# Second linear of a feed-forward layer by pairs of row tiles, in seven integer products of 16 matmuls each

**Profiler page.** One profiled execution on the slowest core, in us unless ns is written; L12 is line 12 of the kernel. 1 busy time (PEld: TensorE's weight loads), 2 busy tenths in 40 slices (PEclk: granted clock), 3 DMA queues, 4 the chain that ended last, 5 costly groups with the idle time before them and its releaser, 6 DMA issues.

```text
span 1672.3 us, 25444 instructions; the slowest of 8 cores (1666.0 to 1672.3 us)
## 1 busy us (share of the span) xinstructions
PE 1593.8 (95%) x8340; PEld 761.4 (46%) x8340; DVE 812.1 (49%) x1868; ACT 667.2 (40%) x1144; POOL 123.0 (7%) x206
## 2 busy tenths in 40 slices
PE   6999889999999999599999999999999999999995
PEld 3444445545444454244444444444444444444442
DVE  1333334444445432355565555655556555565542
ACT  1445544534333234143433434334343343433431
POOL 3100000000000000001010010100101101010000
PEclk9999989999999999799999999999999999999997
DMA  9966337666254344202111121111211111111000
GB/s 149 216 181 187 121 123 209 200 189 193 77 183 146 127 156 177 89 26 76 39 51 64 38 76 39 49 65 39 75 40 46 69 39 69 45 41 49 14 26 26
DMA packets 53777, 159.79 MB, mean 96 GB/s; under 512 B 6352, under 2 KB 14544, under 8 KB 53648
## 3 DMA queue, kind: packets, MB, share of 16 engines
q1 hardware_dynamic: 29232, 79.77, 16.0%
q0 software_dynamic: 19808, 61.61, 12.6%
q10 hardware_dynamic: 4608, 16.78, 2.5%
HBM read 126.68 MB, written 41.94 MB: 101 GB/s over the span
## 4 chain that ended last, share of the span: by engine, by line
PE 90%; DMA 4%; DVE 2%; issue 2%; ACT 2%; ACTq 0%; SPq 0%; POOL 0%; DVEq 0%; POOLq 0%
PE pav L1224 27%; PE bank L1205 26%; PE pav L1143 13%; PE bank L1115 11%; PE bank L1099 5%; PE bank L1173 2%; PE bank L1076 1%; DMA med<-w1t 1%; PE bank L1197 1%; DMA med<-w2t 1%; DMA y1pre_h<-med 1%; PE bank L1087 1%; PE bank L1064 1%; PE pav L1228 1%; DMA big<-enc 0%
## 5 line engine op out<-in xcount | busy, mean ns | idle before, releaser
L1205 PE MATMUL bank<-big,med 128*128 128x512 fp8e4 x2048 | 478.6, 382 | 0.0
L1224 PE MATMUL pav<-big,med 128*128 128x512 fp8e4 x2048 | 453.7, 380 | 0.0
L747 ACT ACTIVATE big<-bank,stats 128x512 f32<-128x512 f32 x256 | 176.5, 691 | 556.5 <-PE bank L1205 549.3
L1224 PEld LDWEIGHTS pav<-big,med 128*128 128x128 bf16 x2048 | 199.6, 98 | 235.6 <-issue 2.0
L1205 PEld LDWEIGHTS bank<-big,med 128*128 128x128 bf16 x2048 | 195.3, 98 | 223.2 <-issue 27.1
L928 DVE TENSOR_REDUCE stats<-big 128x1 f32<-128x512 f32 x256 | 174.9, 686 | 185.0 <-ACT big L747 184.2
L1115 PE MATMUL bank<-big,med 128*128 128x512 bf16 (+3 forms) x1152 | 251.7, 364 | 1.4 <-DVE med L805 1.4
L1143 PE MATMUL pav<-big,med 128*128 128x512 bf16 x1056 | 233.3, 379 | 1.1 <-ACT med L660 1.1
L673 ACT CAST med<-bank 128x1024 bf16<-128x1024 int8 x160 | 162.0, 1014 | 24.3 <-PE bank L1175 16.9
L1143 PEld LDWEIGHTS pav<-big,med 128*128 128x128 bf16 x1056 | 102.9, 98 | 122.0 <-issue 2.4
L1115 PEld LDWEIGHTS bank<-big,med 128*128 128x128 bf16 x1152 | 107.7, 98 | 103.9 <-issue 4.6
(11 more groups left out here) (98 smaller groups left out, 1071.7 us busy)
## 6 DMA issues: line engine op xcount, KB each, us to landing
med<-w1t SPq DMA_DIRECT2D x60, 512.0 KB, 6.2
med<-w2t SPq DMA_DIRECT2D x60, 512.0 KB, 5.5
y1pre_h<-med ACTq DMA_DIRECT2D x32, 512.0 KB, 3.7
med<-y1pre_h POOLq DMA_DIRECT2D x32, 512.0 KB, 3.6
med<-enc POOLq DMA_DIRECT2D x32, 512.0 KB, 4.5
out<-med POOLq DMA_DIRECT2D x32, 512.0 KB, 3.3
big<-enc POOLq DMA_DIRECT2D x32, 256.0 KB, 16.3
w1q_h<-med SPq DMA_DIRECT2D x32, 128.0 KB, 3.6
```

What stands on the lines that cost most here:

```text
L747: q.activation(hbig(sup), bank[pf.slot[i, sup]][:, :], AF.Gelu, scale=s1c[:, i % 2:i % 2 + 1]).then_inc(s_g, 1)
L1205: mm = t.matmul(bank[pf.slot[i, sup]][:, :], xf[:, 128 * d:128 * (d + 1)], w1tb(d)[:, 512 * sup:512 * (sup + 1)], start=False, stop=(d == 7))
L1224: t.matmul(pav[:, 512 * hf:512 * (hf + 1)], hf_[:, 128 * c:128 * (c + 1)], w2tb(c)[:, 512 * hf:512 * (hf + 1)], start=(c == 0), stop=False)
```

**Old kernel.**

| | us |
|---|---|
| time, median of 3 runs (lowest to highest) | 1677.17 (1674.39 to 1697.29) |
| the profiled execution's own time | 1673.83 |
| its span on the slowest core | 1672.3 |
| TensorE matmuls busy | 1593.8 (95%) |
| VectorE busy | 812.1 (49%) |
| ScalarE busy | 667.2 (40%) |
| GpSimd busy | 123.0 (7%) |
| matmuls of the first linear, L1205 (2048) | 478.6 |
| matmuls of the second linear, L1224 (2048) | 453.7 |

**Computes.**

```python
def reference(x, R, W1, b1, W2, b2):             # x: (8, 4096, 1024) f32, W1: (4096, 1024), W2: (1024, 4096)
    s = (x @ R) @ x.T + causal_mask              # per batch element
    x = layernorm(x + softmax(s) @ x)
    h = gelu(bitlinear(x, W1, b1))               # exact gelu
    return layernorm(x + bitlinear(h, W2, b2))

def bitlinear(x, W, b):
    w_scale = clip(mean(abs(W)), 1e-5)
    Wq = clip(round(W / w_scale), -1, 1)         # ternary
    x_scale = clip(max(abs(x), axis=-1), 1e-5)
    xq = clip(round(x * 127 / x_scale), -128, 127)
    return (xq @ Wq.T) * (x_scale / 127) * w_scale + b
```

**Modification.** The second linear of a pair of tiles (rows A11 A12 over A21 A22, by halves of the 4096 hidden columns; weights B11, B12, B21, B22 by halves of both sides) is done in seven products of 16 matmuls, by sums of the factors: `S1 = A21 + A22`, `S2 = S1 - A11`, `S3 = A11 - A21`, `S4 = A12 - S2` (fp16, GpSimd, each pair) and `T1` to `T4` of the weights (fp8, once, on GpSimd and VectorE). A product takes one half of `pav` (128x512); the first product is copied by ScalarE to `v12` (SBUF), and VectorE adds the products to the rows in 11 steps. The last pair is done as before. The second bias is no longer a matmul: GpSimd adds it to the rows. The scale row that went with the transposed rows is gone. `NY`, the row buffers, is 8 in place of 6. The weights come in two streams, one on the sync queue for the quantization, one on GpSimd's for the sums. VectorE prepares tile 1's rows before its loop. The core of the diff, blank lines left out:

```diff
-NY = 6
+NY = 8
...
+PRODUCTS = {
+    "P1": ("A11", "B11"),
+    "P2": ("A12", "B21"),
+    "P6": ("S2", "T2"),
+    "P7": ("S3", "T3"),
+    "P5": ("S1", "T1"),
+    "P3": ("S4", "B22"),
+    "P4": ("A22", "T4"),
+}
+PNAMES = list(PRODUCTS)
+READS = ["P1", "P2", "V", "Vy", "U", "Uy", "Uz", "P5", "P5b", "P3", "P4"]
...
-            for c, p in zip(W_LOADS, W_PREV):
-                if p is not None:
-                    kind, j, at_step = p.readers[-1]
-                    w_stores(W_QUANTS[at_step])
-                    if kind == "sum":
-                        q.wait_ge(s_wabs, j + 1)
-                q.dma_start(wslot(c.slot), w_src(c.chunk)).then_inc(s_wld[c.slot], 16)
+            for n in range(64):
+                if n >= 2:
+                    w_stores(n - 1)
+                q.dma_start(wslot(n % 2), w_src(n)).then_inc(s_wld[n % 2], 16)
...
+            for n in range(64):
+                if n >= 2:
+                    q.wait_ge(s_wabs, n - 1)
+                q.dma_start(wslot(2 + n % 2), w_src(n)).then_inc(s_wld[2 + n % 2], 16)
...
+            def add_bias(i):
+                q.wait_ge(s_xq, i + 1)
+                y = y1t(i % NY)
+                q.tensor_tensor(y, y, b2b, ALU.add).then_inc(s_yb, 1)
...
+            def sums(r):
+                a, b = hq_fm(0), hq_fm(1)
+                q.wait_ge(s_tc, tc.index["h", 2 * r + 1, 3] + 1)
+                if r >= 1:
+                    q.wait_ge(s_pr, pr[r - 1, "P3"])
+                q.tensor_tensor(S_fm(1), b[:, 0:2048], b[:, 2048:4096], ALU.add).then_inc(s_S, 1)
+                q.wait_ge(s_S, 4 * r + 1)
+                q.tensor_tensor(S_fm(2), S_fm(1), a[:, 0:2048], ALU.subtract).then_inc(s_S, 1)
+            def sums_more(r):
+                a, b = hq_fm(0), hq_fm(1)
+                q.tensor_tensor(S_fm(3), a[:, 0:2048], b[:, 0:2048], ALU.subtract).then_inc(s_S, 1)
+                q.wait_ge(s_S, 4 * r + 2)
+                q.tensor_tensor(S_fm(4), a[:, 2048:4096], S_fm(2), ALU.subtract).then_inc(s_S, 1)
+            q.wait_ge(s_b2, 16)
+            add_bias(0)
+            for g in range(4):
+                q.wait_ge(s_w2[g], 16)
+                q.wait_ge(s_w2[4 + g], 16)
+                t2, t3 = (T_fm(n, g).rearrange("p (r n) -> p r n", r=4) for n in (1, 2))
+                q.tensor_tensor(t3, w2q(1, 1, g), w2q(0, 1, g), ALU.subtract, saturate=False).then_inc(s_tp3, 1)
+                q.wait_ge(s_tp3, 2 * g + 1)
+                q.tensor_tensor(t2, t3, w2q(0, 0, g), ALU.add, saturate=False).then_inc(s_tp3, 1)
+            for p in range(NP + 2):
+                a, b, r = 2 * p, 2 * p + 1, p - 1
+                if p >= 2:
+                    rstd_second(2 * (p - 2) + 1)
+                    out_store(2 * (p - 2))
+                    out_store(2 * (p - 2) + 1)
+                if 0 <= r < NW:
+                    sums(r)
+                next_load(2 * p + 4)
+                if 2 * p + 2 < NT:
+                    rstd_first(2 * p + 2)
+                if 0 <= r < NW:
+                    sums_more(r)
+                if b < NT:
+                    add_bias(b)
+                next_load(2 * p + 5)
+                if 2 * p + 2 < NT:
+                    add_bias(2 * p + 2)
+                if 1 <= p <= NP:
+                    rstd_second(2 * (p - 1))
+                if 2 * p + 3 < NT:
+                    rstd_first(2 * p + 3)
...
             def h_out(i, k):
-                if i >= 2:
-                    q.wait_ge(s_mm2, i - 1)
-                by_fours(("h", i, k), hq_fm(i % 2)[:, 1024 * k:4224 if k == 3 else 1024 * (k + 1)])
+                r = i // 2 - 1
+                if i % 2 == 0 and r >= 0:
+                    q.wait_ge(s_pr, pr[r, "P2"])
+                    q.wait_ge(s_S, 4 * (r + 1))
+                if i % 2 and r >= 0:
+                    q.wait_ge(s_pr, pr[r, "P4"])
+                by_fours(("h", i, k), hq_fm(i % 2)[:, 1024 * k:1024 * (k + 1)])
...
+            def copy_first(r):
+                q.wait_ge(s_pr, pr[r, "P1"])
+                if r >= 1:
+                    q.wait_ge(s_rd, rd[r - 1, "Uz"])
+                q.copy(v12, pav[:, 512 * (r % 2):512 * (r % 2 + 1)]).then_inc(s_p1, 1)
...
+            def add_part(i, hf, count, part, last, done):
+                y = y1t(i % NY)[:, 512 * hf:512 * (hf + 1)]
+                j = 2 * (i % 2) + hf
+                v.wait_ge(s_pr, count)
+                v.wait_ge(s_yb, i + 1)
+                v.wait_ge(s_rd, done - 1)
+                v.scalar_tensor_tensor(y, part, s2c[:, i % 4:i % 4 + 1], y, ALU.mult, ALU.add,
+                                       accum_out=rowsB[:, j:j + 1] if last else None).then_inc(s_rd, 1)
+            def read_part(r, name):
+                product = {"V": "P6", "U": "P7"}.get(name[0], name[:2])
+                part = pav_half((r + PNAMES.index(product)) % 2)
+                if name in ("V", "U"):
+                    v.wait_ge(s_pr, pr[r, product])
+                    v.wait_ge(s_p1, r + 1)
+                    v.wait_ge(s_rd, rd[r, name] - 1)
+                    v.tensor_tensor(v12, part, v12, ALU.add).then_inc(s_rd, 1)
+                    return
+                tile, hf = {"P1": (0, 0), "P2": (0, 0), "Vy": (0, 1), "Uy": (1, 0), "Uz": (1, 1),
+                            "P5": (0, 1), "P5b": (1, 1), "P3": (0, 1), "P4": (1, 0)}[name]
+                add_part(2 * r + tile, hf, pr[r, product], v12 if name[0] in "VU" else part,
+                         name in ("P2", "P5b", "P3", "P4"), rd[r, name])
...
+            xprep_a(1)
+            xprep_b(1)
+            def weight_sum(n, g):
+                to = T_fm(n, g).rearrange("p (r n) -> p r n", r=4)
+                if n == 0:
+                    v.wait_ge(s_w2[g], 16)
+                    v.wait_ge(*av_done[NT - 1])
+                    v.tensor_tensor(to, w2q(0, 1, g), w2q(0, 0, g), ALU.subtract, saturate=False).then_inc(s_td, 1)
+                else:
+                    v.wait_ge(s_tp3, 2 * g + 2)
+                    if g == 3:
+                        for j in range(3):
+                            v.wait_ge(s_wst[j], 16 * wst_all[j])
+                    v.tensor_tensor(to, w2q(1, 0, g), T_fm(1, g).rearrange("p (r n) -> p r n", r=4),
+                                    ALU.subtract, saturate=False).then_inc(s_td, 1)
+            for p in range(NP + 2):
+                a, b, r = 2 * p, 2 * p + 1, p - 1
+                win = 0 <= r < NW
+                plain = r == NW
+                if r >= 1:
+                    epi_b(2 * r - 1)
+                if a < NT:
+                    red(a, 0)
+                    red(a, 1)
+                if p >= 1 and b < NT:
+                    xprep_a(b)
+                if a < NT:
+                    red(a, 2)
+                if p >= 1 and b < NT:
+                    xprep_b(b)
+                if a < NT:
+                    red(a, 3)
+                if p >= 2:
+                    final(2 * p - 4)
+                    final(2 * p - 3)
+                if win:
+                    read_part(r, "P1")
+                    read_part(r, "P2")
...
+                if a + 2 < NT:
+                    ysum(a + 2)
+                if a < NT:
+                    red(a, 4)
+                    red(a, 5)
+                    if a + 2 < NT:
+                        variance(a + 2)
+                    red(a, 6)
+                    if p == 0:
+                        weight_sum(0, 0)
+                        weight_sum(0, 1)
+                    red(a, 7)
+                    quant_h(a)
+                if win:
+                    for name in READS[2:7]:
+                        read_part(r, name)
+                if p == 0:
+                    weight_sum(0, 2)
+                    weight_sum(0, 3)
+                if b < NT:
+                    red(b, 0)
+                    red(b, 1)
+                if a + 2 < NT:
+                    xprep_a(a + 2)
+                if b < NT:
+                    red(b, 2)
+                if a + 2 < NT:
+                    xprep_b(a + 2)
+                if b < NT:
+                    red(b, 3)
+                if win:
+                    read_part(r, "P5")
+                    read_part(r, "P5b")
+                    read_part(r, "P3")
+                    epi_a(2 * r, rd[r, "P3"])
+                if b + 2 < NT:
+                    ysum(b + 2)
+                if b < NT:
+                    red(b, 4)
+                    red(b, 5)
+                    if win:
+                        epi_b(2 * r)
+                    if b + 2 < NT:
+                        variance(b + 2)
+                    red(b, 6)
+                    red(b, 7)
+                    quant_h(b)
+                if p == 0:
+                    for g in range(4):
+                        weight_sum(3, g)
+                if win:
+                    read_part(r, "P4")
+                    epi_a(2 * r + 1, rd[r, "P4"])
...
...
+            def product(r, name):
+                fa, fb = PRODUCTS[name]
```

(176 more changed lines are left out.)

218 lines of the change are left out of this document (84 added, 134 removed).

**After the run.** Slower: a run takes 6.7% more time than it did.

| | us |
|---|---|
| time before, same comparison (4 runs) | 1675.86 |
| time after, median of 4 runs (lowest to highest) | 1794.24 (1791.98 to 1794.72) |
| ratio after to before | 1.067, 95% interval 1.059 to 1.076 |
| the profiled execution's own time, and its span | 1794.16, 1792.2 |
| TensorE matmuls busy | 1575.3 (88%) |

The kernel is 6.7% slower.

A forecast was written before the change was run, and what follows sets the result against it. The prediction took TensorE to bound the second phase; stalls on GpSimd's sums outweighed the saving by 6 us over 15 pairs and the turn added 13: 1677 + 6 + 13 = 1696 us, range 1612 to 1750.

The forecast's parts named there:

- What the change saves on TensorE: Second phase, each of 15 pairs: 16 matmuls, two bias lines and two scale transposes go, 4.2 us a pair, 63 us in all.
- The price of a sum of 128x2048 on GpSimd: Each pair's four sums on GpSimd: 4.4 us taken for one, though no row showed a wide GpSimd operation.
- VectorE's 11 reads of the products: Second phase: 11 reads of 128x512 replace two of 128x1024, about 5 us a pair, fitting VectorE's idle time.
- the load on VectorE: Second phase: VectorE, at some 58%, takes about 5 us a pair more of reads within its idle time.
- such a hindrance: Aside without its own chance: if VectorE and GpSimd hinder each other, the time is 1740 us.
- The stall: TensorE in each pair, waiting for GpSimd's sums: 3r - 8.6 us for a sum of r, 4.6 us at 4.4.
- The first sum, S1: GpSimd's queue: S1 starts behind two output stores, about 4 us after the first linear's half ahead of P2 ends.
- The turn from attention to the second phase: Tile 1 comes sooner, but tile 2's x waits behind eight weight sums on GpSimd: 13 us more.
- tile 2's rows: At the turn: rstd waits behind eight GpSimd weight sums (35 us), so tile 2 is transposed near 732, not 719.4.
- Tile 1 did come sooner: At the turn from attention to the second phase, tile 1 was said to come sooner; no size given.
- 4.5 us a sum: GpSimd's sums at the Trainium skill's fp32 figure, 4497 ns: the time would be some 7 us more.
- the 1618 us for quick sums: Strongest opposing case, without its own chance: GpSimd's 16-bit sums take 3 us or less, nothing stalls, 1618 us.

**Why the prediction was wrong.**

The forecast was 1696 us, between 1612 and 1750, within 2% of before; the kernel took 1794. The main cause: the sums that the change puts on GpSimd hold VectorE up, and TensorE waits for VectorE. Three runs show it for the pairs of tiles, where 87 of the 120 us were lost. Without the four sums of a pair the kernel took 1646 us, 55.8 us a pair; with four such sums that nobody waited for and that shared no data with anyone it took 1795 us, 65.1 us a pair, and in its pairs the trace shows no engine waiting for GpSimd; with the same sums, waited for as in the change but made by VectorE, it took 1666 us, 57.2 us a pair.

- What the change saves on TensorE was right. The forecast said a pair's own work falls from 59.8 to about 55.6 us; 55.8 was measured, with TensorE never idle, once the sums were gone.
- The price of a sum of 128x2048 on GpSimd was right: 4.4 us was taken, 4.04 to 4.80 measured. No row of before showed one, so its closeness is in part luck. VectorE's 11 reads of the products cost nothing by themselves, as was said.
- The step that failed is the load on VectorE, "about 5 us a pair, which fit its idle time". It counted VectorE's own instructions and took their durations from before, with nothing for GpSimd's sums beside them. They changed: the row sum went from 1.23 to 4.84 us and four quantizations from 3.0 to 12.1 us in nearly every pair. The forecast knew such a hindrance and gave it 1740 us as an aside, with no instruction named and no sum worked out; the range ended at 1750.
- The stall was put at 4.6 us a pair, by a chain of waits on two of the four sums, S2 and S3. TensorE did wait 6.2 us for S2, and lost 2.2 us more to a lower granted clock (0.75) behind it. But this wait was not the bound: with TensorE freed from all four sums the kernel took 1824 us, 30 us more, as it then stood 9.8 us at the transposes for VectorE's quantization. A chain of waits names the wait that ended last, not the one whose removal pays.
- The first sum, S1, was expected 4 us behind the first half of the first linear, and started 8.2 us behind it (1032.2 against 1023.9), since the two output stores ahead of it in GpSimd's queue wait for VectorE's normalizations, and VectorE had stood 4.0 us for a ScalarE square. With S1 and S2 ahead of those stores the profiled execution took 1824 us, as the early sums held up the preparation of the next rows (a cast of 8 columns: 3.71 us, not 0.18).
- The turn from attention to the second phase was put at 13 us more. It was 29 us by TensorE's busy time between 640 and 800 us, and without the weight sums on both engines the kernel took 33 us less. The forecast had these eight sums on GpSimd only delay tile 2's rows (transposed near 732 forecast, 738.8 measured, 719.4 before); they also held VectorE's work (two weight sums 10.94 us, where two later ones with GpSimd idle took 4.49; three quantizations 12.64 us, for 2.06), and TensorE waited 21 us for a gelu block behind them. Tile 1 did come sooner, at 680.3 and not 694.2 us, and no gain of it is to be seen in the total.
- Two numbers of the forecast don't follow from its working. With 4.5 us a sum in place of 4.4 the total rises by 3 x 0.1 x 15 and 0.8 us for the eight weight sums, some 5 us and not 7; and the 1618 us for quick sums isn't worked out, where 1677 less 63 us is 1614. Neither bears on the miss.

The parts add up: 14 pairs, from tile 2 to tile 30, took 87 us more than before, and 33 us were lost ahead of them and behind them; leaving out the weight sums gave back as much. What stays open: how much of the 149 us between the kernel without the four sums (1646 us) and the one where nobody waited for them (1795 us) falls to each held instruction; how the turn's loss is split between hold and VectorE's own weight sums; and what the kernel would take with the weight sums moved away from GpSimd as well; the kernel whose row sums are made by VectorE still does only 112.9 us of TensorE work in the turn against 135.1 before, so there is some 22 us in it. That was not tried.

**What to carry to other kernels.**

An idle engine isn't free if it shares a way to memory with a busy one: before work goes to GpSimd, list VectorE's instructions that will run beside it (those with two SBUF inputs and the fast one-input ones) and charge each up to the length of the run of GpSimd instructions it meets. Test a suspected wait by taking it away and a suspected collision by adding the same work uncoupled; only the second brought the loss to light here. Where VectorE has room (here it was busy 39.5 of a pair's 55.8 us without the sums), its own 16-bit sum can be the cheaper one: 1.22 us, where GpSimd's took 4.04.

**What the hardware showed that was not expected.**

- VectorE's quantization was held for 10.04 us by three GpSimd sums in a row (4.04, 4.04 and 2.33 us), in 12 of 15 pairs. With the first two of a pair's four sums moved ahead of the output stores, the same three stood in a row, and one quantization got through after each sum (2.63 us the first, where 0.75 is its length alone). What decides whether VectorE gets its turn stays open; in all, four quantizations took 10.5 to 12.1 us either way.
- Even a VectorE cast of 8 columns was held (3.71 us for 0.18), while a reduction (0.69 us) was not.
- VectorE adds two 16-bit tiles of 2048 columns in 1.22 us, as long as it takes over two fp32 tiles of 1024 columns (1.22 to 1.23 us). The Trainium skill, VectorE: DVE Perf Modes, section "The perf-mode tier table", gives 1224 ns for the former; the trace agrees.
- Behind an idle stretch of 6 to 10 us TensorE's granted clock was 0.71 to 0.75 for the next 8 to 9 us in two runs and 0.57 for the next 6 us in a third (a mix of 1.2 and 2.4 GHz), and the matmuls behind that ran at their usual pace. Each such wait cost 2.2 to 2.6 us more than its own length.
